# Both key tiles of four heads multiplied with their values in one visit

### Which function is being tuned?

```python
energy = jnp.einsum('bqhd,bkhd->bhqk', q, k)
attn = jax.nn.softmax(energy / jnp.sqrt(jnp.float32(D)), axis=-1)
out = jnp.einsum('bhqk,bkhd->bqhd', attn, v).reshape(B, S, D)
```

### Which lines change?

`probs_v` now runs for both key tiles (q = 0 and 1) in one visit: after heads 5, 9 and 13 for quads 0 to 2 of the attention whose scores are being shifted, and after head 1 of the next slot for quad 3. Before, q = 0 stood after heads 5, 9, 13 and 1 and q = 1 after heads 7, 11, 15 and 3. In the loop, seven small products stand one head later or earlier, and ScalarE copies the finished heads (`save_heads`) after heads 10 and 2, where they mostly stood after heads 12 and 4; a few neighbours move along. The slots ahead of the loop and behind it get the same `save_heads` shift (not shown).

```diff
...
-    "B0": [(2, "shift1", "B0", 0, "Y"), (2, "mix", "B", -1, "X"), (4, "route", "A", 1, "Y"), (6, "turn1", "A", 3, "X"),
-           (8, "values", "A", 4, "Y"), (11, "shift0", "B1", 0, "Y"), (14, "turn0", "B0", 0, "X")],
-    "B1": [(2, "shift1", "B1", 0, "Y"), (4, "project", "B1", 1, "Y"), (6, "turn1", "B0", 0, "X"),
-           (7, "values", "B0", 1, "Y"), (9, "norm2", "B", -1, "X"), (10, "shift0", "A", 4, "Y"),
+    "B0": [(2, "shift1", "B0", 0, "Y"), (3, "mix", "B", -1, "X"), (4, "route", "A", 1, "Y"), (7, "turn1", "A", 3, "X"),
+           (7, "values", "A", 4, "Y"), (11, "shift0", "B1", 0, "Y"), (15, "turn0", "B0", 0, "X")],
+    "B1": [(2, "shift1", "B1", 0, "Y"), (3, "project", "B1", 1, "Y"), (6, "turn1", "B0", 0, "X"),
+           (7, "values", "B0", 1, "Y"), (10, "norm2", "B", -1, "X"), (10, "shift0", "A", 4, "Y"),
            (11, "context", "B0", 0, "X"), (15, "turn0", "B1", 0, "X")],
     "A": [(2, "shift1", "A", 4, "Y"), (2, "norm_x", "A", 5, "X"), (6, "project", "A", 5, "Y"),
           (6, "turn1", "B1", 0, "X"), (7, "values", "B1", 1, "Y"), (10, "shift0", "B0", 1, "Y"),
           (11, "norm1", "A", 2, "Y"), (12, "context", "B1", 0, "X"), (14, "project", "B0", 2, "Y"),
-          (14, "turn0", "A", 4, "X")],
+          (15, "turn0", "A", 4, "X")],
...
                     if maxima and real(k, maxima[1]):
                         scores(k, *maxima, h)
-                    if h in (1, 3) and last and real(k, last[1]):
-                        probs_v(k, *last, 3, h // 2)
-                    if h % 2 and h >= 5 and attend and real(k, attend[1]):
-                        probs_v(k, *attend, (h - 5) // 4, (h - 5) // 2 % 2)
+                    if h == 1 and last and real(k, last[1]):
+                        for q in range(QT):
+                            probs_v(k, *last, 3, q)
+                    if h in (5, 9, 13) and attend and real(k, attend[1]):
+                        for q in range(QT):
+                            probs_v(k, *attend, h // 4 - 1, q)
                     for when, stage, kind, off, bank in TENSOR_WORK[name]:
                         if when == h and real(k, off):
                             work(k, stage, kind, off, bank)
...
-                "B0": [(2, save_shift, "B0", 0, 1), (3, send_shift, "B0", 0, 1), (5, save_heads, "A", 3, 1), (6, scale_inner, 2), (10, save_v, "A", 4),
-                       (11, save_shift, "B1", 0, 0), (12, send_shift, "B1", 0, 0), (11, save_heads, "B0", 0, 0), (12, route_exp, 1)],
+                "B0": [(2, save_shift, "B0", 0, 1), (3, send_shift, "B0", 0, 1), (2, save_heads, "A", 3, 1), (6, scale_inner, 2), (10, save_v, "A", 4),
+                       (11, save_shift, "B1", 0, 0), (12, send_shift, "B1", 0, 0), (10, save_heads, "B0", 0, 0), (12, route_exp, 1)],
                 "B1": [(2, save_shift, "B1", 0, 1), (3, send_shift, "B1", 0, 1), (2, save_heads, "B0", 0, 1), (5, save_qk, "B1", 1, 0),
-                       (5, save_qk, "B1", 1, 1), (6, save_qk, "B1", 1, 2), (7, save_v, "B0", 1), (10, save_norm2, -1),
-                       (11, save_shift, "A", 4, 0), (12, send_shift, "A", 4, 0), (12, save_context, "B0", 0), (12, save_heads, "B1", 0, 0)],
-                "A": [(3, save_shift, "A", 4, 1), (4, send_shift, "A", 4, 1), (3, save_norm_x, 5), (4, save_heads, "B1", 0, 1),
+                       (5, save_qk, "B1", 1, 1), (6, save_qk, "B1", 1, 2), (7, save_v, "B0", 1), (11, save_norm2, -1),
+                       (11, save_shift, "A", 4, 0), (12, send_shift, "A", 4, 0), (12, save_context, "B0", 0), (10, save_heads, "B1", 0, 0)],
+                "A": [(3, save_shift, "A", 4, 1), (4, send_shift, "A", 4, 1), (3, save_norm_x, 5), (2, save_heads, "B1", 0, 1),
                       (6, save_qk, "A", 5, 0), (6, save_qk, "A", 5, 1), (7, save_qk, "A", 5, 2), (9, save_v, "B1", 1),
-                      (10, save_shift, "B0", 1, 0), (11, send_shift, "B0", 1, 0), (12, save_norm1, 2), (12, save_heads, "A", 4, 0),
+                      (10, save_shift, "B0", 1, 0), (11, send_shift, "B0", 1, 0), (12, save_norm1, 2), (10, save_heads, "A", 4, 0),
                       (13, save_context, "B1", 0), (14, save_qk, "B0", 2, 0), (14, save_qk, "B0", 2, 1),
                       (15, save_qk, "B0", 2, 2)],
...
```

More of the change, by code:

```diff
@@ L964, in _ @@
                               (8, save_v, "A", 2), (12, save_shift, "A", 0, 0), (13, send_shift, "A", 0, 0)],
-                "attend A0": [(2, save_shift, "A", 0, 1), (3, send_shift, "A", 0, 1), (8, save_norm_x, 3), (9, save_heads, "A", 0, 0),
+                "attend A0": [(2, save_shift, "A", 0, 1), (3, send_shift, "A", 0, 1), (8, save_norm_x, 3), (10, save_heads, "A", 0, 0),
                               (11, save_shift, "A", 1, 0), (12, send_shift, "A", 1, 0), (13, save_qk, "A", 3, 0), (13, save_qk, "A", 3, 1),
@@ L967, in _ @@
                               (13, save_qk, "A", 3, 2)],
-                "attend A1": [(2, save_shift, "A", 1, 1), (3, send_shift, "A", 1, 1), (4, save_heads, "A", 0, 1), (9, save_v, "A", 3),
-                              (11, save_shift, "A", 2, 0), (12, send_shift, "A", 2, 0), (12, save_heads, "A", 1, 0), (15, scale_inner, 0)],
+                "attend A1": [(2, save_shift, "A", 1, 1), (3, send_shift, "A", 1, 1), (2, save_heads, "A", 0, 1), (9, save_v, "A", 3),
+                              (11, save_shift, "A", 2, 0), (12, send_shift, "A", 2, 0), (10, save_heads, "A", 1, 0), (15, scale_inner, 0)],
@@ L970, in _ @@
                 "attend A2": [(0, save_norm1, 0), (2, save_shift, "A", 2, 1), (3, send_shift, "A", 2, 1),
-                              (4, save_heads, "A", 1, 1), (4, save_qk, "B0", 0, 0), (4, save_qk, "B0", 0, 1),
+                              (2, save_heads, "A", 1, 1), (4, save_qk, "B0", 0, 0), (4, save_qk, "B0", 0, 1),
                               (5, save_qk, "B0", 0, 2), (9, save_v, "B0", 0), (11, save_shift, "A", 3, 0), (12, send_shift, "A", 3, 0),
-                              (12, save_heads, "A", 2, 0), (13, save_qk, "B1", 0, 0), (13, save_qk, "B1", 0, 1), (13, save_qk, "B1", 0, 2)],
+                              (10, save_heads, "A", 2, 0), (13, save_qk, "B1", 0, 0), (13, save_qk, "B1", 0, 1), (13, save_qk, "B1", 0, 2)],
@@ L974, in _ @@
                 "attend A3": [(1, scale_inner, 1), (2, save_shift, "A", 3, 1), (3, send_shift, "A", 3, 1), (4, save_v, "B1", 0),
-                              (4, save_norm_x, 4), (5, save_heads, "A", 2, 1), (6, save_norm1, 1), (8, save_qk, "A", 4, 0), (8, save_qk, "A", 4, 1),
+                              (4, save_norm_x, 4), (2, save_heads, "A", 2, 1), (6, save_norm1, 1), (8, save_qk, "A", 4, 0), (8, save_qk, "A", 4, 1),
                               (9, save_qk, "A", 4, 2), (12, route_exp, 0), (12, save_shift, "B0", 0, 0), (13, send_shift, "B0", 0, 0),
-                              (13, save_heads, "A", 3, 0), (14, save_qk, "B0", 1, 0), (14, save_qk, "B0", 1, 1), (15, save_qk, "B0", 1, 2)],
@@ L978, in _ @@
-                "first B0": [(2, save_shift, "B0", 0, 1), (3, send_shift, "B0", 0, 1), (5, save_heads, "A", 3, 1),
+                              (10, save_heads, "A", 3, 0), (14, save_qk, "B0", 1, 0), (14, save_qk, "B0", 1, 1), (15, save_qk, "B0", 1, 2)],
+                "first B0": [(2, save_shift, "B0", 0, 1), (3, send_shift, "B0", 0, 1), (2, save_heads, "A", 3, 1),
                             (7, save_qk, "B1", 1, 0), (7, save_qk, "B1", 1, 1), (8, save_qk, "B1", 1, 2),
                             (9, scale_inner, 2), (9, route_exp, 1), (10, save_v, "B0", 1), (11, save_shift, "B1", 0, 0),
-                            (12, send_shift, "B1", 0, 0), (12, save_heads, "B0", 0, 0)],
@@ L982, in _ @@
-                "first B1": [(2, save_shift, "B1", 0, 1), (3, send_shift, "B1", 0, 1), (4, save_heads, "B0", 0, 1), (5, save_v, "B1", 1),
+                            (12, send_shift, "B1", 0, 0), (10, save_heads, "B0", 0, 0)],
+                "first B1": [(2, save_shift, "B1", 0, 1), (3, send_shift, "B1", 0, 1), (2, save_heads, "B0", 0, 1), (5, save_v, "B1", 1),
                             (7, save_norm1, 2), (9, save_qk, "B0", 2, 0), (9, save_qk, "B0", 2, 1), (10, save_qk, "B0", 2, 2), (10, save_norm2, -1),
@@ L984, in _ @@
                             (11, save_shift, "B0", 1, 0), (12, send_shift, "B0", 1, 0), (12, save_context, "B0", 0),
-                            (12, save_heads, "B1", 0, 0)],
-                "next B0": [(2, save_shift, "B0", 1, 1), (3, send_shift, "B0", 1, 1), (4, save_heads, "B1", 0, 1),
+                            (10, save_heads, "B1", 0, 0)],
+                "next B0": [(2, save_shift, "B0", 1, 1), (3, send_shift, "B0", 1, 1), (2, save_heads, "B1", 0, 1),
                             (7, save_qk, "B1", 2, 0), (7, save_qk, "B1", 2, 1), (8, save_qk, "B1", 2, 2),
@@ L988, in _ @@
                             (9, scale_inner, 3), (9, route_exp, 2), (10, save_v, "B0", 2), (10, save_context, "B1", 0), (11, save_shift, "B1", 1, 0),
```

(24 more changed lines are left out.)

### What did one profiled run look like?

How to read it: one execution, slowest core, us unless ns; L and a number is a source line. 1 busy time by engine, 2 the same in 40 slices (tenths; PEclk the granted TensorE clock), 3 DMA queues, 4 the chain that set the end, 5 groups by cost and what they waited for, 6 DMA issues and landing times.

```text
span 890.6 us, 24919 instructions
## 1 busy us (share of the span) xinstructions
PE 831.9 (93%) x7652; PEld 507.1 (57%) x7652; DVE 704.5 (79%) x1857; ACT 636.0 (71%) x1386; POOL 265.1 (30%) x420
## 2 busy tenths in 40 slices
PE   4888788999999999999999999999999999998995
PEld 2344444656656656655665656565665555554884
DVE  5768586898989898888888888888797877781776
ACT  4366565787887877777877777777787777667651
POOL 4214342323232324242323333333322231100233
PEclk9999898999999999999999999999999999999998
DMA  7621443232322223222232322223231432200011
GB/s 179 107 45 37 88 121 105 70 91 67 87 68 79 79 70 88 66 77 78 75 84 69 89 66 73 82 71 91 64 98 37 103 79 67 71 12 2 13 41 42
DMA packets 57086, 65.25 MB, mean 73 GB/s; under 512 B 6179, under 2 KB 50852, under 8 KB 52516
## 3 DMA queue, kind: packets, MB, share of 16 engines
q1 hardware_dynamic: 55300, 63.74, 27.1%
q10 hardware_dynamic: 1728, 0.79, 0.3%
HBM read 42.69 MB, written 20.97 MB: 71 GB/s over the span
## 4 chain that ended last, share of the span: by engine, by line
PE 70%; issue 4%; ACT 4%; DVE 4%; POOL 2%; DVEq 1%; DMA 1%; ACTq 0%; POOLq 0%
PE o_ps L764 20%; PE e_ps L746 19%; PE s_ps L736 15%; PE miscY L684 4%; PE miscX L659 3%; PE miscY L690 3%; ACT probs L861 2%; PE miscX L724 2%; PE miscY L671 1%; DVE rowmax L1097 1%; PE miscX L715 1%; ACT heads_out L867 1%; DMA qs<-shiftrow 1%; POOL result L620 1%; POOL rsf L614 1%
## 5 line engine op out<-in xcount | busy, mean ns | idle before, releaser
L1097 DVE TENSOR_REDUCE rowmax<-s_ps 128x2 f32<-128x512 f32 x768 | 513.5, 684 | 125.2 <-PE s_ps L736 121.8
L861 ACT ACTIVATE probs<-e_ps 128x512 f32<-128x512 f32 x768 | 444.3, 597 | 157.0 <-PE e_ps L746 151.5
L736 PE MATMUL s_ps<-ks,qs 126*128 126x256 bf16 x1536 | 301.0, 278 | 15.1 <-DVE rowmax L1097 7.4
L746 PE MATMUL e_ps<-qs,ks 128*128 128x256 bf16 x1536 | 299.2, 277 | 13.0 <-ACT probs L861 6.5
L764 PE MATMUL o_ps<-probs,vext 128*32 128x256 f32 x3072 | 247.5, 394 | 0.1
L746 PEld LDWEIGHTS e_ps<-qs,ks 128*128 128x128 bf16 x1536 | 123.3, 99 | 144.5 <-ACT probs L861 81.0
L736 PEld LDWEIGHTS s_ps<-ks,qs 126*128 126x128 bf16 x1536 | 146.3, 99 | 50.5 <-DVE rowmax L1097 21.0
L764 PEld LDWEIGHTS o_ps<-probs,vext 128*32 128x32 f32 x3072 | 60.7, 108 | 82.5 <-issue 77.7
L365 POOL TENSOR_TENSOR rest<-qk,parts 128x512 f32<-128x512 f32 x47 | 55.2, 1174 | 166.0 <-ACT parts L901 166.0
L373 POOL TENSOR_TENSOR parts<-rest,parts 128x512 bf16<-128x512 f32 x47 | 54.4, 1157 | 3.8
L867 ACT ACTIVATE heads_out<-o_ps 128x256 f32<-128x256 f32 x96 | 36.2, 377 | 15.8 <-PE o_ps L764 12.0
(11 more groups left out here) (133 smaller groups left out, 848.1 us busy)
## 6 DMA issues: line engine op xcount, KB each, us to landing
part_scratch<-parts SPq DMA_DIRECT2D x48, 384.0 KB, 2.8
qs<-part_scratch SPq DMA_DIRECT2D x47, 192.0 KB
ks<-part_scratch SPq DMA_DIRECT2D x47, 192.0 KB
qs<-part_scratch SPq DMA_DIRECT2D x47, 128.0 KB
ks<-part_scratch SPq DMA_DIRECT2D x47, 128.0 KB
qs<-part_scratch SPq DMA_DIRECT2D x49, 64.0 KB
ks<-part_scratch SPq DMA_DIRECT2D x49, 64.0 KB
out<-result SPq DMA_DIRECT2D x16, 128.0 KB, 1.8
```

The source lines that it names most:

```text
L736: last = pe.matmul(s_ps[h % 2][:, q * T:(q + 1) * T], qs[r][0:SHIFT, h, q * 128:(q + 1) * 128], ks[r][0:SHIFT, h, :], start=True, stop=True)
L746: last = pe.matmul(e_ps[h % 2][:, q * T:(q + 1) * T], ks[r][:, h, q * 128:(q + 1) * 128], qs[r][:, h, :], start=True, stop=True)
L861: act.activation(probs[:, h, :], e_ps[h % 2][:, :], ACT.Exp).then_inc(e_done, 1)
L1097: dve.tensor_reduce(rowmax[:, h // HALF, :, h % HALF:h % HALF + 1], s_ps[h % 2][:, :].rearrange("p (q n) -> p q n", q=QT), AX_X, ALU.max). ...
```

### How long did it take before?

| | before |
|---|---|
| median of three executions | 889.23 us (889.11 to 890.08) |
| the profiled execution: its time | 892.44 us |
| the profiled execution: its span | 890.6 us |
| TensorE matmul busy | 831.9 us (93%) |
| VectorE busy | 704.5 us (79%) |
| ScalarE busy | 636.0 us (71%) |
| GpSimd busy | 265.1 us (30%) |
| mean granted TensorE clock | 0.986 |
| chain that ended last: TensorE's share | 70% |
| of it e_ps L746, s_ps L736, o_ps L764 | 19%, 15%, 20% of the span |

### What did the forecast say?

The prediction took TensorE alone to set the pace (busy 297.51 of 300 us mid-kernel). From 889 us it took 37 us off for merged visits and gave 14 us back for waits: 866 us, range 852 to 880 us.

### What happened to the run time?

The edit cost 4.7% of the run time.

| | before | after |
|---|---|---|
| median of four executions | 889.65 us (889.11 to 892.1) | 932.34 us (930.3 to 932.51) |
| span of the profiled execution | 890.6 us | 928.5 us |
| TensorE matmul busy | 831.9 us | 813.9 us |
| VectorE busy | 704.5 us | 722.3 us |
| TensorE's waits for rowmax (L736) | 7.4 us, 18 times | 29.6 us, 56 times |

The kernel became slower: the ratio of the times is 1.0469 (1.0444 to 1.0494).

The account below looks back on a forecast made before the run.

Parts of the forecast that it names:

- The saving on TensorE's own stream: Visits of probabilities times values: one visit with both key tiles pays entry and exit once, 31 to 44 us over 192 pairs.
- the 0.21 to 0.25 us that the forecast had estimated: Inside a visit: time of one f32 pass, four column strips side by side; 0.43 to 0.50 us of a visit is work.
- The give-back: Heads without a visit, start and tail: TensorE waits again for score tiles, 14 us of the 37 us taken off.
- the premise that time taken from TensorE's stream is time taken from the end: Middle of the kernel: TensorE alone sets the pace, busy 297.51 us from 300 to 600 us, so its savings shorten the kernel.
- The small products are only moved: Small products in TensorE's stream: claimed to be only moved, with no time of their own put on the moves.
- The rival: Long visit starves VectorE of scores, then TensorE waits: 0.25 us per visit, 48 us against 37 saved, about 900 us; chance 0.08.

### Why was the prediction wrong?

The forecast was 866 us, faster; measured were 932.34 us, slower.

**The saving on TensorE's own stream was right.** Forecast were 31 to 44 us from one entry and exit for two key tiles. Measured: two visits, each multiplying one key tile of four heads, took 1.32 us, the merged one takes 1.09 us, so 0.23 us for each of 192 pairs, 44 us; the busy time of the visits fell by 40 us (247.5 to 207.3 us). The second key tile added 0.43 us, two passes of about 0.215 us, the low end of the 0.21 to 0.25 us that the forecast had estimated. The Trainium skill, "TensorEngine Tiling (Array Packing)", Key Properties, says that changing the tiling mode drains TensorE, and that separate tiles run in parallel. The trace agrees on the second: the eight records of the second key tile, on four strips, moved the stream on by 0.43 us, where four f32 records of a projection with as many columns on the whole array (L684) moved it on by 0.87 us. About 0.2 us around each visit, which a second key tile doesn't pay again, fits the drain; no run separates it from other costs of getting in and out.

**The give-back was the step that failed.** What TensorE would lose again by waiting was put at 14 us, on the ground of VectorE's busy share (86% before, 90% forecast), and no row gave that size. It was about 87 us: the 44 us saved and the 42.7 us by which the kernel became slower. With the visits merged and nothing else moved, the kernel ended 22.9 us slower (913.94 against 891.01 us), so the merge by itself lost about 67 us on the way; the moved products and copies bring the rest. With it fell the premise that time taken from TensorE's stream is time taken from the end. A busy share of 90% leaves room on the average of a turn of the loop. But the merged visit makes TensorE's demands uneven: 1.1 us in which no scores are made, then three heads that each want a score tile of two after 0.44 us, while one row maximum takes VectorE 0.68 us and stands in line with its other work.

**The main cause of the slowdown is that VectorE and ScalarE hand back the score tiles too late in the heads without a visit, and this is shown by shortening these readers.** With half of each row maximum left out, the merge turned from 22.9 us slower to 4.2 us faster (879.54 against 883.69 us without it); with half of the exponentials left out as well it won 16.1 us (856.85 against 872.98 us). So the saving is real, and it was eaten there. Even so some 28 of the 44 us don't come out: in the loop 1.0 of 2.8 us a turn is won, and 48 of the 192 pairs stand outside the loop, where the 44 us take TensorE to set the pace as well. The waits left in the loop are mostly for ScalarE's copies from the small banks, of which there is one tile each; that these copies keep the rest was not shown.

**Part of the lateness is a collision, and it wasn't foreseen.** The merge shifted VectorE's scaling of u (a small normalisation, two instructions once in a turn) under a GpSimd subtraction of 1.16 us: the pair took 1.44 us, not 0.51, in each of eleven turns. Moving only that scaling one head earlier took the merged visit alone from 913.94 to 901.47 us, 12 us of its 22.9, and VectorE's busy time from 719.7 to 707.4 us (704.5 before). Halving the row maximum ended the collision too, so these 12 us are part of the swing from 22.9 us lost to 4.2 us won, not a gain beside it.

**"The small products are only moved" was wrong.** That put a term at nothing without a reason. The moves alone, with the old visits, made the kernel 16.3 us slower (907.31 against 891.01 us); on top of the merge, the moves and the shifted copies of the finished heads add about 20 us, and no run had these copies alone. Two of the moves put a producer next to its consumer. norm2 came to stand one head ahead of the context transposes that need its bank, which then waited for ScalarE's copy 12 times, 13.2 us in all (4.5 us with the merge alone); putting that one move back gave about 10 us (922.46 against 932.34 us). The mix product came to stand behind head 3, and VectorE's list has the addition that reads it right behind that head's maximum; with the moves alone VectorE idled 15.5 us for it and in the full change 7.7 us, against 0.4 us before. The lists of all engines have to be read together, and the prediction read TensorE's alone for these moves.

**The rival came nearer, but was too small.** It said that the long visit starves VectorE of scores and TensorE waits afterwards, at 0.25 us per visit and 900 us in all. The merge alone lost about 0.35 us per visit (67 us over 192), and the moves came on top. VectorE's side of it: with the merge alone it idled 192.5 us (912.2 us of span less 719.7 busy), against 186.1 us before, though a kernel 44 us shorter would have left it only 142 us. So some 50 us of the loss, near the rival's 48, is time in which VectorE had nothing to do, and the other 15 us is the stretching of its instructions, which the rival didn't have; that the long visit itself makes all of this idle time is not shown. The rival was given a chance of 0.08, and the forecast started from TensorE being busy for 297.51 of 300 us in the middle of the kernel before; that says that the schedule of before had no wait there, not that another order of the same work has none.

### What carries over to other kernels?

When an engine is nearly always busy because its list is interleaved evenly with what its two-deep tiles can take, work taken out of the list is only worth something if the spacing stays even: compare the longest stretch without a long visit with the time in which the readers give a tile back, not the engines' shares of busy time. Before moving a small product by one head, look up in each other engine's list who reads its tile, who needs its bank next, and at which head; and after any shift in time look for instructions whose mean has grown.

### What did the runs show of the hardware?

In this kernel VectorE's instructions stretched to the end of a GpSimd instruction that was under way. With the merge alone, the scaling of u (128 x 128 f32 from on-chip memory to on-chip memory) has a median of 340 ns and reached 1270 ns, the small shift instruction (128 x 16, two inputs in on-chip memory) a median of 167 ns and up to 1176 ns; in the turn that was read both ended within 0.1 us of a GpSimd subtraction, and VectorE's busy time over the kernel rose by 15 us (704.5 to 719.7 us) for the same instructions. The reductions of whole rows from the score tiles kept their 683 ns. The Trainium skill, "SBUF — State Buffer", Who interferes with whom, says that VectorE and GpSimd share a pair of ports as an exclusive lock, taken by VectorE's two-port modes and, for reads, by instructions with two SBUF inputs, and that whoever comes second is blocked fully. The trace agrees that one of the two is held until the other has ended: before the change the scaling of u began 0.3 us ahead of GpSimd's subtraction and took 0.51 us for the pair, and in the merged kernel it began 0.2 us ahead, and the second instruction of the pair, which began within 0.1 us of GpSimd's start, took 1.27 us, until GpSimd's 1.16 us were over. GpSimd's spans are too rough to show which of these two came first, and no row shows in which mode the scaling ran.
